# Transposed x from memory, centred projection weights, and a new order of the steps

### Which function is being tuned?

```python
xn = _layernorm(x, axis=-1)                     # (x - mean) / sigma
# attention: retention with 8 heads of 32, decay D, causal
Q = _xpos(einsum('bse,hed->bhsd', xn, W_Q)); K = _xpos(einsum(..., W_K), downscale=True)
V = einsum('bse,hed->bhsd', xn, W_V)
Y = einsum('bhst,bhtv->bhsv', einsum('bhsd,bhtd->bhst', Q, K) * D[None], V)
Yn = normalized over each head's 32 values, * gn_weight + gn_bias
gate = xn @ W_G;  gate = gate * sigmoid(gate)
attn = gate * Yn @ W_O
# feed-forward: both operands of each product quantized to FP4 in blocks of 16, then dequantized
gate = fp4_linear(xn, w_gate)                   # w_gate, w_up: 704 x 256
h = silu(gate) * fp4_linear(xn, w_up)
ffn = fp4_linear(h, w_down)                     # 256 x 704
out = x + attn + ffn
```

### What does the change do?

- Memory holds x a second time, transposed within each tile. The projections q, k, v and gate read this raw transposed x; ScalarE copies its high part and GpSimd computes its low part. Only xq is still transposed by TensorE, so two transposes of 128 x 128 replace four.
- In the set-up each input column of these four weights has its mean over the 256 features taken off, so that the mean of x drops out. 1/sigma comes in behind the products: in the two rotary multiplications on VectorE and as the scale of ScalarE's two activations of v and gate. 1/sigma is kept in a ring of eight.
- The weights come packed in the layout of the chip memory; the head-wise centring of the v weights is a product with a constant matrix. For most weight groups the low part is made by TensorE (transpose, minus high part) and copied by ScalarE instead of being a difference on VectorE.
- Every engine has a new order. The normalization of x runs two tiles ahead rather than three to four, the masked scores' products and the quantization of h are one step later, and the last step is 66 and not 65. The banks of transposed h and of the key-value product change.

```diff
-        xT_hi = sb("xT_hi", [P, 2 * KD, P], F32R)
-        xT_lo = sb("xT_lo", [P, 2 * KD, P], F32R)
+        xT_in = sb("xT_in", [P, SLOTS, KD, P])
+        xT_hi = sb("xT_hi", [P, KD, P], F32R)
+        xT_lo = sb("xT_lo", [P, KD, P], F32R)
+        xqT_hi = sb("xqT_hi", [P, KD, P], F32R)
+        xqT_lo = sb("xqT_lo", [P, KD, P], F32R)
-        b_kv = bank[3]
+        b_kv = bank[0]
-        b_hT = [bank[0], bank[1]]
+        b_hT = [bank[2], bank[3]]
 # SyncE
+            def load_turned(t):
+                if t >= SLOTS:
+                    sp.wait_ge(x_low, t - SLOTS + 1)
+                ...
+                sp.dma_start(xT_in[:, t % SLOTS], xT[t]).then_inc(xT_loaded[t % 2], 16)
             load(0)
...
+            load_gate_up(0)
+            sp.dma_start(by_head[:], by_head_d).then_inc(by_head_landed, 16)
+            load_gate_up(1)
             load(1)
...
+            sp.dma_start(w_qkvg[:], w_qkvg_d).then_inc(qkvg_landed, 16)
+            load_turned(0)
+            load_gate_up(2)
...
+            load(4)
+            sp.dma_start(cos[:, 1:, :], cos_d[:, 1:, :]).then_inc(tables_landed[1], 16)
+            sp.dma_start(sin[:, 1:, :], sin_d[:, 1:, :]).then_inc(tables_landed[1], 16)
 # GpSimd, in step(i)
+                if exists(i + 1):
+                    t = i + 1
+                    pool.wait_ge(x_high, t + 1)
+                    pool.tensor_tensor(xT_lo[:], xT_in[:, t % SLOTS], xT_hi[:].bitcast(F32), ALU.subtract).then_inc(x_low, 1)
 # VectorE, in step(i)
-                    dve.tensor_tensor(xT_lo[:], tiles(b_xT), xT_hi[:].bitcast(F32), ALU.subtract).then_inc(xT_low, 1)
-                    dve.tensor_tensor(pairs(qk_sin[:]), pairs(b_qk)[:, :, ::-1], pairs(sin[:, t % CHUNKS, :]),
-                                      ALU.mult).then_inc(rope_sin, 1)
+                    dve.scalar_tensor_tensor(pairs(qk_sin[:]), pairs(b_qk)[:, :, ::-1], rstd[:, t % RING, 0:1], pairs(sin[:, t % CHUNKS, :]),
+                                             ALU.mult, ALU.mult).then_inc(rope_sin, 1)
+                    dve.wait_ge(xT_high, t + 1)
+                    dve.tensor_tensor(xqT_lo[:], tiles(b_xT[:, 0:D]), xqT_hi[:].bitcast(F32), ALU.subtract).then_inc(xT_low, 1)
+                    dve.scalar_tensor_tensor(pairs(qk_cos[:]), pairs(b_qk), rstd[:, t % RING, 0:1], spread(cos[:, t % CHUNKS, :], 2),
+                                             ALU.mult, ALU.mult).then_inc(rope_cos, 1)
 # ScalarE, in step(i)
-                    act.activation(xT_hi[:], tiles(b_xT), ACT.Copy).then_inc(xT_high, 1)
+                    act.activation(xqT_hi[:], tiles(b_xT[:, 0:D]), ACT.Copy).then_inc(xT_high, 1)
+                    act.activation(gate[:], b_vg[:, D:2 * D], ACT.Silu, scale=rstd[:, t % RING, 0:1]).then_inc(gate_silu, 1)
+                    act.activation(val[:], b_vg[:, 0:D], ACT.Copy, scale=rstd[:, t % RING, 0:1]).then_inc(v_copy, 1)
+                    act.activation(xT_hi[:], xT_in[:, t % SLOTS], ACT.Copy).then_inc(x_high, 1)
 # TensorE, step(i) after, in its order
+   qk(i)                 waits x_low(i)
+   state product(i-1)    waits state_copy, masked1(i-1)
+   transpose xq(i) x2    waits x_quant(i)
+   transpose z(i-2)      waits z_ready(i-2)
+   transpose h(i-2) x6   waits masked0(i-1), h_twice(i-2)
+   yT(i-1), kv(i-1), down h0(i-2)
+   gu_c(i)               waits xT_low(i), yT_copy(i-1)
+   transpose y(i-1), transpose qk(i)   waits rope_add(i)
+   gu_b(i), gu_a(i), vg(i), down h1, l1, l0(i-2), out(i-2)
+   scores(i)             waits h1_mul(i), v_copy(i);  then out_lo(i-2)
 # set-up
+            def turn_rest(*groups):
+                for m in groups:
+                    ...
+                    for j, src in enumerate(sources(m)):
+                        pe.matmul(b[:, j * P:(j + 1) * P], src, ident[:], start=j == 0, stop=False, is_transpose=True)
+                    pe.matmul(shaped(b), ident_neg[:], hi, start=False, stop=True).then_inc(w_rest, 1)
-FIRST, LAST = -4, 65
+FIRST, LAST = -4, 66
+    return dict(x=x, xT=x.reshape(TILES, P, KD, P).transpose(0, 3, 2, 1),
+                w_qkvg=rows(np.concatenate([heads(w_q), heads(w_k), heads(w_v), w_g.T], 0)), w_o=rows(w_o),
+                gn=np.stack([gn_w, gn_b]), w_gu=rows(np.concatenate(w_gu, 0)), w_down=rows(w_down))
```

More of the change, by code:

```diff
@@ L31 @@
 SLOTS = 8
+RING = 8
 EPS = 1e-5
@@ L184, in block_kernel @@
         w_sized = sem("w_sized")
-        w_divided = sem("w_divided")
+        w_divided = [sem(f"w_divided{n}") for n in range(len(PARTS))]
         w_abs = sem("w_abs")
@@ L189, in block_kernel @@
         w_high = sem("w_high")
-        w_low = sem("w_low")
+        negated = sem("negated")
+        w_doubled = sem("w_doubled")
+        w_rest = sem("w_rest")
+        w_low = [sem(f"w_low{m}") for m in range(2 * len(PARTS))]
+        w_cleared = sem("w_cleared")
+        qkvg_summed = sem("qkvg_summed")
+        qkvg_mean = sem("qkvg_mean")
+        qkvg_centred = sem("qkvg_centred")
+        qkvg_turned = sem("qkvg_turned")
+        qkvg_rest = sem("qkvg_rest")
         v_centred = sem("v_centred")
@@ L249, in block_kernel @@
+        x_shifted = sem("x_shifted")
+        gate_scaled = sem("gate_scaled")
+        xT_high = sem("xT_high")
+        z_high = sem("z_high")
+        hT_high0 = sem("hT_high0")
+        hT_high1 = sem("hT_high1")
+        yT_copy = sem("yT_copy")
+        h_abs = sem("h_abs")
+        squared = sem("squared")
+        x_abs = sem("x_abs")
+        k_copy = sem("k_copy")
+        q_copy = sem("q_copy")
+        silu0_done = sem("silu0_done")
         silu1_done = sem("silu1_done")
-        x_normed = sem("x_normed")
@@ L325, in bounds, with weight_group @@
             return PARTS[n], slice(PARTS[n].start // BLOCK, PARTS[n].stop // BLOCK)
[L327 to L338, removed]
+        def weight_group(m):
+            n, k = divmod(m, 2)
+            if n < GU_PARTS:
+                cols = GU_COLS[n]
+                return w_gu_hi[:, k, cols], w_gu_lo[:, k, cols], lambda b: b[:, 0:cols.stop - cols.start]
+            a, z = ((0, 4), (4, KF))[k]
+            cols = slice((n - GU_PARTS) * P, (n - GU_PARTS + 1) * P)
+            return w_dn_hi[:, a:z, cols], w_dn_lo[:, a:z, cols], lambda b: tiles(b[:, 0:(z - a) * P])
         block = ctx.enter_context(nc.Block())
@@ new lines, in step @@
+                if exists(i + 1):
+                    t = i + 1
+                    pool.wait_ge(x_inverted, t + 1)
+                    pool.tensor_tensor(blocks(x_quot[:]), blocks(xn[:, t % 2, :]), spread(x_inv[:]), ALU.mult).then_inc(x_divided, 1)
+                if exists(i - 1) or exists(i + 2):
+                    t = i - 1
+                    if exists(t):
+                        pool.wait_ge(y_var, t + 1)
+                    if exists(t + 3):
+                        pool.wait_ge(x_moments, t + 4)
+                    pool.tensor_scalar(var_eps[:], moments[:, 1:], EPS, None, ALU.add).then_inc(var_ready, 1)
+                    pool.wait_ge(var_ready, t + 4)
+                    pool.tensor_tensor(rstd[:, (t + 3) % RING, :], var_eps[:], power[:], ALU.pow).then_inc(rstd_ready, 1)
@@ L476, in out_low_parts @@
                 pool.tensor_tensor(w_out_lo[:], w_out[:], w_out_hi[:].bitcast(F32), ALU.subtract).then_inc(wo_low, 1)
-            for i in range(FIRST, -2):
+            for i in range(FIRST, 0):
                 step(i)
-            size(0)
-            step(-2)
-            size(1)
-            step(-1)
-            qkvg_low_parts(1)
             size(2)
-            out_low_parts()
+            size(3)
+            divide(3)
+            size(4)
+            divide(4)
             for i in range(LAST + 1):
@@ L662, in step @@
                     t = i - 1
-                    dve.wait_ge(z_high, t + 1)
-                    dve.tensor_tensor(zT_lo[:], tiles(b_zT), zT_hi[:].bitcast(F32), ALU.subtract).then_inc(z_low, 1)
+                    if t == 0:
+                        dve.wait_ge(mask_landed, 16)
+                    dve.tensor_tensor(probs[:, 0:2, :], quad[:, 0:2, 0:G * P], mask, ALU.mult).then_inc(masked0, 1)
+                    dve.wait_ge(h_recip, t + 1)
+                    dve.tensor_scalar(h_inv[:], h_rec[:], SIX, 1e12, ALU.mult, ALU.min).then_inc(h_inverted, 1)
@@ new lines, in step @@
+                if exists(i + 1):
+                    t = i + 1
+                    dve.wait_ge(x_peak, t + 1)
+                    dve.reciprocal(x_rec[:], x_max[:]).then_inc(x_recip, 1)
+                if exists(i + 2):
+                    t = i + 2
+                    if t == 0:
+                        dve.wait_ge(cleared, 3)
+                    dve.wait_ge(x_stats, t + 1)
+                    dve.bn_aggr(moments[:, 0:2], stats[:]).then_inc(x_moments, 1)
+                    if i == -2:
+                        largest(0)
+                        invert(0)
+                        largest(1)
+                        invert(1)
+                        divide(1)
@@ new lines, in step @@
+                if exists(i - 2):
```

(183 more changed lines are left out.)

888 lines of the change are left out of this document (365 added, 523 removed).

### Where does the old version spend its time?

One profiled execution on the slowest core, in us unless ns is written; L12 is line 12 of the kernel. 1 busy time (PEld: TensorE's weight loads), 2 busy tenths in 40 slices (PEclk: granted clock), 3 DMA queues, 4 the chain that ended last, 5 costly groups with the idle time before them and its releaser, 6 DMA issues.

```text
span 928.4 us, 20337 instructions
## 1 busy us (share of the span) xinstructions
PE 875.1 (94%) x7746; PEld 776.6 (84%) x7746; DVE 851.5 (92%) x1900; ACT 487.8 (53%) x1268; POOL 611.4 (66%) x729
## 2 busy tenths in 40 slices
PE   0478999999999999999999999999999999999996
PEld 0366888898888888888888889888988898889886
DVE  5889999999999999999999999999999999999984
ACT  2154555555555655465555555555555555555552
POOL 4355667667766766676667666766676667666753
PEclk9967999999999999999999999999999999999998
DMA  9100000000000000000000000000000000000000
GB/s 313 37 1 1 24 17 19 24 23 14 24 24 24 13 23 24 24 13 24 24 24 13 24 23 25 13 24 24 20 17 24 24 21 16 24 24 13 7 12 18
DMA packets 28289, 25.16 MB, mean 27 GB/s; under 512 B 8608, under 2 KB 27552, under 8 KB 28064
## 3 DMA queue, kind: packets, MB, share of 16 engines
q1 hardware_dynamic: 23600, 20.52, 7.4%
q10 hardware_dynamic: 4592, 3.34, 1.1%
HBM read 15.47 MB, written 8.39 MB: 26 GB/s over the span
## 4 chain that ended last, share of the span: by engine, by line
PE 91%; DVE 4%; POOL 1%; SPq 1%; DMA 1%; issue 1%; ACT 1%; POOLq 0%; DVEq 0%
PE quad L853 12%; PE quad L854 12%; PE quad L855 12%; PE quad L936 4%; PE quad L966 4%; PE bank L981 3%; PE bank L853 3%; PE bank L854 3%; PE bank L855 3%; PE quad L941 3%; PE bank L908 3%; PE bank L899 3%; PE quad L953 3%; PE quad L926 2%; PE quad L892 2%; PE quad L893 2%
## 5 line engine op out<-in xcount | busy, mean ns | idle before, releaser
L853 PE MATMUL quad<-w_gu_hi,xT_hi 128*128 128x512 f32 (+1 forms) x384 | 151.3, 394 | 10.5 <-DVE w_gu_lo L531 10.5
L854 PE MATMUL quad<-w_gu_lo,xT_hi 128*128 128x512 f32 (+1 forms) x384 | 145.7, 379 | 0.0
L855 PE MATMUL quad<-w_gu_hi,xT_lo 128*128 128x512 f32 (+1 forms) x384 | 144.9, 377 | 0.0
L452 POOL TENSOR_SCALAR var_eps<-moments 128x9 f32<-128x9 f32 x67 | 19.3, 288 | 172.5 <-DVE moments L680 169.4
L454 POOL TENSOR_TENSOR rstd<-var_eps,power 128x9 f32<-128x9 f32 x67 | 122.3, 1826 | 5.6
L729 ACT ACTIVATE state<-state_sum 32x64 f32<-32x64 f32 x224 | 57.1, 255 | 113.0 <-DVE state_sum L697 95.7
L415 POOL TENSOR_TENSOR qk<-qk_cos,qk_sin 128x512 f32<-128x512 f32 x64 | 82.9, 1295 | 50.7 <-DVE qk_cos L572 50.7
L433 POOL TENSOR_TENSOR h_quot<-h,h_inv 128x704 f32<-128x704 f32 x64 | 88.9, 1390 | 28.1 <-DVE h_inv L631 27.8
L853 PEld LDWEIGHTS quad<-w_gu_hi,xT_hi 128*128 128x128 f32 x384 | 73.7, 192 | 19.8 <-DVE w_gu_lo L531 11.7
L787 ACT ACTIVATE h_magic<-h_quot 128x704 bf16<-128x704 f32 x64 | 50.6, 791 | 68.4 <-POOL h_quot L433 68.4
L431 POOL TENSOR_TENSOR gate_gn<-gate,gn 128x512 f32<-128x512 f32 x64 | 82.6, 1290 | 1.9 <-ACT gate L767 1.9
(11 more groups left out here) (137 smaller groups left out, 2861.5 us busy)
## 6 DMA issues: line engine op xcount, KB each, us to landing
x_in<-in_L_attn_X_dram SPq DMA_DIRECT2D x64, 128.0 KB, 2.1
out_dram<-y_out SPq DMA_DIRECT2D x64, 128.0 KB, 1.7
sin<-const_sin_dram ACTq DMA_DIRECT2D x1, 1792.0 KB, 9.4
cos<-const_cos_dram ACTq DMA_DIRECT2D x1, 896.0 KB, 4.7
raw<-in_L_ffn_w_down_dram SPq DMA_DIRECT2D x2, 352.0 KB, 9.5
raw<-in_L_ffn_w_gate_dram SPq DMA_DIRECT2D x2, 256.0 KB, 4.3
raw<-in_L_ffn_w_up_dram SPq DMA_DIRECT2D x2, 256.0 KB, 4.8
w_qkvg<-in_L_attn_W_Q_dram ACTq DMA_DIRECT2D x2, 128.0 KB, 3.5
```

The lines of the kernel that those rows point to most:

```text
L853: pe.matmul(out, hi[:, k], w_hi[:, k], start=start, stop=False)
L854: pe.matmul(out, hi[:, k], w_lo[:, k], start=False, stop=False)
L855: return pe.matmul(out, lo[:, k], w_hi[:, k], start=False, stop=stop)
```

### What were the times without the change?

| | before |
|---|---|
| time, median of 3 runs | 931.03 us (930.01 to 931.41) |
| time of the profiled execution | 930.23 us |
| its span | 928.4 us |
| TensorE busy | 875.1 us, 94% of the span |
| VectorE busy | 851.5 us, 92% |
| ScalarE busy | 487.8 us, 53% |
| GpSimd busy | 611.4 us, 66% |
| chain that ended last, TensorE's share | 91% |
| mean granted TensorE clock | 0.982 |

### What happened to the run time?

The kernel now needs 2.3% less time.

| | before | after |
|---|---|---|
| time, median | 930.84 us (930.01 to 931.41, 4 runs) | 909.49 us (908.67 to 909.89, 4 runs) |
| ratio after to before, 95% interval | | 0.977 (0.9753 to 0.9787) |
| time of the profiled execution, span | 930.23 us, 928.4 us | span 906.9 us |
| TensorE, VectorE, ScalarE, GpSimd busy | 875.1, 851.5, 487.8, 611.4 us | 870.9, 834.6, 493.7, 673.4 us |
| mean granted TensorE clock | 0.982 | 0.994 |

The account below looks back on a forecast made before the run. The prediction took TensorE to bound the steady state and summed 930 - 14 (tiles) - 12 (set-up) + 4 (end) = 908 us. The range was 894 to 922 us, held 8 times in 10.

Parts of the forecast that it names:

- 14 (steady part): Steady state: two of four x transposes leave every tile, worth 0.22 us a tile, 14 us over 64 tiles.
- 12 (set-up): Set-up: packed weights, x needed only two tiles ahead, big tables late and work moved off VectorE gain 12 us together.
- 4 (end): Kernel end: one step more leaves h's quantization and the chain with GpSimd's power open, costing 4 us.
- TensorE bounds the steady part: Steady state: TensorE is busy 199.93 of 200 us at full clock, 13.3 us a tile.
- each transpose taken from it is worth its own time: Steady tiles on TensorE: four transposes take 0.44 us in the chain, so removing two saves 0.22 us.
- the rest of the tile on TensorE stays as it is: Steady tiles on TensorE: implied by counting the transposes' 0.22 us in full, taking the tile from 13.3 to 13.1 us.
- VectorE follows with a tile of 12.4 us: Steady state: VectorE's remainder of x shrinks from 692 to about 415 ns, its tile from 12.65 to about 12.4 us.
- a chain row of 9.26 us: Set-up: at 10.58 us the chain waits 9.26 us for a tile of x behind many small weight loads.
- some 5 us of work that moves from VectorE to TensorE and ScalarE: Set-up: some 5 us of differences, copies and centring leave VectorE, busy with weight rounding between 70 and 80 us.
- The row of GpSimd's power: Kernel end: the chain with GpSimd's power, 1.84 us, stands open, part of the 4 us cost.
- the new order might make TensorE wait in every tile: Steady-state rival: waits of 0.6 us a tile cost 38 us, giving about 946 us; slower had chance 0.06.

### Why the time came out as forecast, and the terms did not

The forecast was 908 us as 930 - 14 (steady part) - 12 (set-up) + 4 (end); the kernel takes 909.5 us. The main cause of the measured gain of 21.4 us is the set-up, with 17.1 us; the steady part gave 4.9 and the end cost 0.5. That the time was right to 1.5 us is luck: two errors, 9 us too much for the tiles and 8.6 us too little for set-up and end, cancelled.

- **That TensorE bounds the steady part, and that each transpose taken from it is worth its own time: right.** TensorE is busy for 200.00 of 200 us at a granted clock of 1.00 (its 2.4 GHz level), and with the two transposes put back the kernel took 922.9 us, 13.4 more, or 0.211 us a tile for a forecast of 0.22.
- **That the rest of the tile on TensorE stays as it is: this step failed.** The term of 14 us came out as 4.9. The tile went from 13.323 to 13.245 us, by 0.077 and not 0.218, because the 24 products of 512 columns in it follow each other every 232.8 ns after the change and every 228.4 before. That is 0.105 us a tile, 6.7 us in all. Three quarters of it come from where buffers lie: with the transposed x, and all buffers behind it, at the old addresses modulo 2048 bytes and in the old order, these products came every 229.6 ns and the kernel took 905.5 us, 4.0 less. With everything from the transposed x on moved by 32 bytes they stayed at 232.9 ns, but the products of 256 and 384 columns came faster, and that also took 4 us off (905.6 us). What makes up the last quarter is not shown. For the rhythm itself, the Trainium skill's page "TensorE: Matmul & The Clock Gate", section "Wait — 56ns, not 53.3ns?", gives N / 2.4 GHz + 2.5 ns between back-to-back matmuls, 215.7 ns at 512 columns. These traces do not agree: here, where each product has a stationary operand of its own loaded ahead of it, the distance is 13 to 17 ns longer (228.4 and 232.8 ns), and it differs between two kernels at the same granted clock. The other 2.4 us of the missing 9 are the sum of small gains and losses where one group of products follows another, and were not isolated.
- **That VectorE follows with a tile of 12.4 us: right in effect, off in size.** 189.40 us of 200 at 13.245 us a tile make 12.54 us. The remainder of x shrank as forecast (692 to 423 ns), but h_grid grew from 893 to 1209 ns. In the new order it starts while GpSimd's x_quot (x times its inverse scales) runs, and var_eps (the variance plus epsilon) follows x_quot. In the steady part, GpSimd and VectorE:

```profile
403.64 0.62 POOL L452 TENSOR_TENSOR x_quot<-xn,x_inv 128x256 f32<-128x256 f32 x1 [1.50 <-DVE x_inv L630]
404.23 0.91 POOL L459 TENSOR_SCALAR var_eps<-moments 128x9 f32<-128x9 f32 x1
403.80 1.21 DVE L642 SCALAR_TENSOR_TENSOR h_grid<-h_magic,h_diff 128x704 f16<-128x704 bf16 x1
```

At the end of the kernel the same pair runs without x_quot:

```profile
880.59 0.88 DVE L642 SCALAR_TENSOR_TENSOR h_grid<-h_magic,h_diff 128x704 f16<-128x704 bf16 x1
880.76 0.83 POOL L459 TENSOR_SCALAR var_eps<-moments 128x9 f32<-128x9 f32 x1 [1.64 <-DVE moments L640]
```

So x_quot lengthens h_grid, from 0.88 to 1.21 us, and h_grid in turn lengthens var_eps, from the 0.26 us it takes in the steady part of the kernel before to 0.83 or 0.91; var_eps does not lengthen h_grid. Whichever started first kept its own time. The Trainium skill's page "SBUF — State Buffer", section "Who interferes with whom", says that a VectorE instruction with two inputs in SBUF contends with a GpSimd instruction that reads SBUF. h_grid reads two such inputs, and the trace agrees, with these numbers. It cost no time, since VectorE is not the limit.
- **That the set-up gains 12 us: right in sign, too small; it is 17.1.** Two of its parts are shown. With one tile of x asked for behind the weights the changed kernel took 915.7 us, 6.2 more, since VectorE then stood for 6.34 us ahead of the first rounding; asking for x early in the kernel before gave 5.8 us. The forecast had named this part, by a chain row of 9.26 us; that is the length of the transfer, and VectorE stood for 4.82 us of it. With the maxima and divisions of the down projection's weights back in the first step, out of a stretch in which VectorE waited anyway, it took 913.9 us, 4.4 more. The forecast did not name this second part. It named some 5 us of work that moves from VectorE to TensorE and ScalarE, and that failed: with the low parts of eight weight groups back on VectorE (4.5 us of work) the kernel took 908.0 us, no more than without. With all three undone it took 919.6 us, 10.1 more. The other 7 us were not isolated. The trace offers, without showing their shares: the packed weights (the first maxima start at 4.36 us and not at 6.04), the low parts of the projection weights, which kept GpSimd for 3.51 us ahead of the scales that VectorE then waited for, and the granted clock, 0.76 between 54 and 92 us before and 0.93 or more in the steps that answer to them (40 to 71 us). The clock looks like the smaller share: the kernel before itself ran with different clocks, and seven executions with a mean granted clock of 0.987 to 0.991 took 929.1 us on average, fourteen with 0.982 to 0.985 took 930.6. By these the clock is worth one or two us, an estimate; the changed kernel has 0.994.
- **That the end costs 4 us: failed; it cost 0.5.** The row of GpSimd's power that carried this term was one of the kernel before, so that wait stood at the end already and was no addition. What the forecast had seen coming did happen on a smaller scale: in the chain after, VectorE's work on the transposed h and on its quantization (890.1 to 892.4 us) comes ahead of the variance, and TensorE waits longer for z, once,

```profile
898.18 0.69 PE L924 MATMUL bank<-ident,z 128*128 128x128 f32 x2 [4.79 <-POOL z L432]
```

where it waited in the kernel before for z and twice for the transposed h:

```profile
912.66 0.39 PE L892 MATMUL quad<-w_dn_hi,hT_hi 128*128 128x256 f32 x1 [1.24 <-ACT hT_hi L751]
916.65 0.69 PE L914 MATMUL bank<-ident,z 128*128 128x128 f32 x2 [3.01 <-POOL z L425]
922.83 0.39 PE L892 MATMUL quad<-w_dn_hi,hT_hi 128*128 128x256 f32 x1 [0.58 <-ACT hT_hi L751]
```

That is 4.83 us of waits before and 5.27 after, with one of 0.48 for the masked scores. The time lost at the end, beyond the tiles' work, is 10.1 us before and 10.6 after.
- **That the new order might make TensorE wait in every tile: it did not.** Between 300 and 500 us no group of TensorE's instructions has idle time ahead of it.

### What carries over to other kernels?

Price a tile's change on the limiting engine from start-to-start distances and check afterwards that the untouched instructions kept theirs: here they moved by 2%, and that ate half the gain. Account for set-up, steady part and end separately, even when the total fits. In a set-up, look at which wait the first chain ends on and which gaps lie ahead of the first step; moving one transfer or filling a gap was worth 4 to 6 us each, while handing 4.5 us of the busiest engine's work to two others was worth nothing. A row of a transfer in the chain gives its whole length; what the transfer costs is the idle time of the engine that waits for it, 4.82 of 9.26 us here.

### What did the runs show of the hardware?

- Products of the same shape and with the same moving weights, at the same granted clock, come every 228.4, 229.6, 232.8 or 232.9 ns in four kernels that differ in buffer addresses and order. With addresses alone changed, 32 unused bytes took 4 us off (909.5 to 905.6 us), and 736 bytes with the old order of buffers took 4 us off as well, in the products of 512 columns rather than those of 256 and 384. Which property of the address matters was not found.
- VectorE's h_grid (704 columns, two inputs in SBUF) takes 0.88 us, 1.21 us where it starts 0.16 us into GpSimd's x_quot of 0.62 us, and 1.01 us where it starts 0.37 us into it (one tile near the end, 867.29 us). GpSimd's var_eps (9 columns) takes 0.26 us, and 0.83 to 0.91 us where it starts during h_grid. The one that started later was lengthened. GpSimd's power (9 columns, 1.83 us), beside which h_grid ran in the kernel before, lengthened it by nothing (0.89 us).
